# Zero rows written in another phase, a product with its operands swapped, and one rectification of four on another engine

### What is the reference?

```python
# layer 1's feed-forward part: weights in {-1, 0, 1}, hidden width 512
h = bitlinear(x, norm1_w, w1)                      # rmsnorm, round to 8 bits, product
h = act_scale * jnp.square(jax.nn.relu(h)) + act_bias
y = bitlinear(h, norm2_w, w2)

# layer 2's mixture: 8 experts of 2048 rows each, hidden width 512
h = jax.nn.relu(jnp.einsum('ecd,ehd->ech', de, fc1_w) + fc1_b)
eo = jnp.einsum('ech,ehd->ecd', h, fc2_w) + fc2_b
out = jnp.sum(gathered * (gates * w)[:, :, None], axis=1)

# layer 3's feed-forward part: an attention (causal), then a mixture of 8 experts, top 2 of them
x = x + attention(layernorm(x, ln1_scale, ln1_shift), wq, wk, wv, wo, bo)
x = x + moe_ff(layernorm(x, ln2_scale, ln2_shift), gate_w, w1, w2, w3)
```

### Which lines change?

Zeroing `regions_in` moves from l1f to l3a, behind that phase's weight loads. In l2f the second product has fc2 stationary and 512 hidden columns moving; its result has features on partitions, so VectorE adds the bias as a column, TensorE turns the sum back (4 transposes for each group, one group later), and VectorE then applies the gate; the ring of row buffers grows from 3 to 4. In l1f, VectorE rectifies the last tile of each group, ahead of its squares, and the turning and keeping of hidden tile 2 moves ahead of the inputs' on TensorE and ScalarE.

```diff
--- before.py
+++ after.py
@@ -290,7 +290,7 @@
 
 
 def attention_phase(nc, name, g, wq=None, bq=None, wk=None, bk=None, wv=None, bv=None, wo=None, bo=None,
-                    context=None, key_mask=None, score_mask=None, ln_scale=None, ln_shift=None, dense=0):
+                    context=None, key_mask=None, score_mask=None, ln_scale=None, ln_shift=None, dense=0, clears=(), zeros=None):
     tiles = g.tiles
     own = context is None
     affine = ln_scale is not None
@@ -371,6 +371,9 @@
 
             for tile, source in loads:
                 sp.dma_start(tile, source, allow_slow_non_contiguous=True).then_inc(weights_loaded, 16)
+            for rows, first, count, done in clears:
+                sp.dma_start(rows[first:first + count, :].rearrange("(p r) d -> p r d", p=P),
+                             bcast(zeros[:, :], [(0, count // P), (1, rows.shape[1])])).then_inc(done, 16)
             if not own:
                 for pair in range(RINGS // 2):
                     load(pair, 2 * pair)
@@ -937,8 +940,9 @@
     weighted_ready, top_ready, top_scaled_ready, from_int_ready, int_inv_ready, to_int_ready, act_gain_ready, rounded_ready = (
         sem(n) for n in ("weighted_ready", "top_ready", "top_scaled_ready", "from_int_ready", "int_inv_ready", "to_int_ready",
                          "act_gain_ready", "rounded_ready"))
-    inputs_turned, ints_kept, hidden_ready, relu_ready, squared_ready, activated, squares_summed = (
-        sem(n) for n in ("inputs_turned", "ints_kept", "hidden_ready", "relu_ready", "squared_ready", "activated", "squares_summed"))
+    inputs_turned, ints_kept, hidden_ready, relu_ready, last_relu_ready, squared_ready, activated, squares_summed = (
+        sem(n) for n in ("inputs_turned", "ints_kept", "hidden_ready", "relu_ready", "last_relu_ready", "squared_ready", "activated",
+                         "squares_summed"))
     mean_square_ready, hidden_scale_ready, weighted_by_pool, weighted_by_dve = (
         sem(n) for n in ("mean_square_ready", "hidden_scale_ready", "weighted_by_pool", "weighted_by_dve"))
     top2_ready, top_scaled2_ready, from_int2_ready, int_inv2_ready, to_int2_ready = (
@@ -1005,8 +1009,14 @@
             def square(group):
                 b = group.of(2)
                 wait_part(dve, squares_summed, group, STREAMS - 1, lag=2)
+                wait_part(dve, hidden_ready, group, STREAMS - 1)
+                wait_part(dve, squared_ready, group, STREAMS - 1, lag=1)
+                nc.vector.tensor_scalar(relu[:, STREAMS - 1, :], hidden_banks[STREAMS - 1], 0.0, None, ALU.max).then_inc(last_relu_ready, 1)
                 for s in streams:
-                    wait_part(dve, relu_ready, group, s)
+                    if s < STREAMS - 1:
+                        wait_part(dve, relu_ready, group, s, STREAMS - 1)
+                    else:
+                        wait_tile(dve, last_relu_ready, group)
                     nc.vector.tensor_tensor(squared[:, b, s, :], relu[:, s, :], relu[:, s, :], ALU.mult).then_inc(squared_ready, 1)
 
             def mean_squares(group):
@@ -1114,7 +1124,10 @@
                 b = group.of(2)
                 wait_tile(pe, ints_kept, group)
                 for s in streams:
-                    wait_part(pe, relu_ready, group, s, lag=1)
+                    if s < STREAMS - 1:
+                        wait_part(pe, relu_ready, group, s, STREAMS - 1, lag=1)
+                    else:
+                        wait_tile(pe, last_relu_ready, group, 1)
                     nc.tensor.matmul(hidden_banks[s], ints_T[:, b, P * s:P * s + P], w1T[:, :], start=True, stop=True).then_inc(hidden_ready, 1)
 
             def turn_hidden(group, s):
@@ -1140,10 +1153,10 @@
                 if c:
                     turn_hidden(c, 0)
                     turn_hidden(c, 1)
+                    turn_hidden(c, 2)
                 if a:
                     turn_inputs(a)
                 if c:
-                    turn_hidden(c, 2)
                     turn_hidden(c, 3)
                 if a:
                     hide(a)
@@ -1161,7 +1174,7 @@
         @block.scalar
         def _(acte):
             def rectify(group):
-                for s in streams:
+                for s in range(STREAMS - 1):
                     wait_part(acte, hidden_ready, group, s)
                     wait_part(acte, squared_ready, group, s, lag=1)
                     nc.scalar.activation(relu[:, s, :], hidden_banks[s], ACT.Relu).then_inc(relu_ready, 1)
@@ -1206,10 +1219,10 @@
                     round_hidden(c)
                     keep_hidden(c, 0)
                     keep_hidden(c, 1)
+                    keep_hidden(c, 2)
                 if a:
                     keep_inputs(a)
                 if c:
-                    keep_hidden(c, 2)
                     keep_hidden(c, 3)
 
             run_steps(acte, groups, parts, step)
@@ -2476,28 +2489,28 @@
     fc1_T = sb("fc1_T", [P, EXPERTS, chunks, P])
     fc2 = sb("fc2", [P, EXPERTS, chunks, P])
     fc1_bias = sb("fc1_bias", [P, EXPERTS, chunks])
-    fc2_bias = sb("fc2_bias", [P, EXPERTS, P])
+    fc2_bias = sb("fc2_bias", [P, EXPERTS])
     gate_T = sb("gate_T", [P, EXPERTS])
     pad_rows = sb("pad_rows", [P, tiles * 2])
     weights_loaded, gate_loaded, copied = sem("weights_loaded"), sem("gate_loaded"), sem("copied")
     loads = [(fc1_T[:, :, :, :].rearrange("p e c d -> p (e c d)"), fc1_w),
              (fc2[:, :, :, :].rearrange("p e c d -> p (e c d)"), fc2_w),
              (fc1_bias[:, :, :].rearrange("p e c -> p (e c)"), fc1_b),
-             (fc2_bias[:, :, :].rearrange("p e d -> p (e d)"), row_on_all(fc2_b, EXPERTS * P)),
+             (fc2_bias[:, :], bass.AP(fc2_b.tensor, fc2_b.offset, [[1, P], [P, EXPERTS]])),
              (pad_rows[:, :], constants["pad_rows"])]
     with nc.Block() as block:
         @block.sync
         def _(sp):
             sp.dma_start(gate_T[:, :], gate_w).then_inc(gate_loaded, 16)
             for tile, source in loads:
-                sp.dma_start(tile, source).then_inc(weights_loaded, 16)
+                sp.dma_start(tile, source, allow_slow_non_contiguous=True).then_inc(weights_loaded, 16)
             sp.wait_ge(gate_loaded, 16)
             sp.wait_ge(weights_loaded, 16 * len(loads))
     capacity_slots(ph, nc, g, sb, sem, psum, send, copied, route_T, gate_T, row_to, constants, capacity)
 
     groups = EXPERTS * capacity // width
     per_expert = groups // EXPERTS
-    BUFS, CHUNK = 3, 8
+    BUFS, CHUNK = 4, 8
     rows_sent = sem("rows_sent")
     rows_loaded = [sem(f"rows_loaded_{b}") for b in range(BUFS)]
     rows_turned = sem("rows_turned")
@@ -2506,6 +2519,7 @@
     hidden_ready = sem("hidden_ready")
     expert_ready = sem("expert_ready")
     biased_ready = sem("biased_ready")
+    answers_turned = sem("answers_turned")
     pad_found = sem("pad_found")
     index_ready = sem("index_ready")
     answers_ready = sem("answers_ready")
@@ -2581,21 +2595,28 @@
 
             def contract(n):
                 if n >= 2:
-                    pe.wait_ge(biased_ready, n - 1)
+                    pe.wait_ge(answers_ready, n - 1)
                 for c in range(chunks):
                     pe.wait_ge(hidden_ready, chunks * n + c + 1)
-                    for s in range(STREAMS):
-                        last = nc.tensor.matmul(sum_bank[n % 2][:, P * s:P * s + P], hidden_buf[:, n % 2, c, P * s:P * s + P],
-                                                fc2[:, n // per_expert, c, :], start=c == 0 and s == 0, stop=c == chunks - 1,
-                                                skip_group_check=True)
+                    last = nc.tensor.matmul(sum_bank[n % 2], fc2[:, n // per_expert, c, :], hidden_buf[:, n % 2, c, :],
+                                            start=c == 0, stop=c == chunks - 1)
                 last.then_inc(expert_ready, 1)
+
+            def turn_answers(n):
+                pe.wait_ge(biased_ready, n + 1)
+                for s in range(STREAMS):
+                    last = nc.tensor.transpose(sum_bank[n % 2][:, P * s:P * s + P], biased[:, n % 2, s, :], g.ident[:, :])
+                last.then_inc(answers_turned, 1)
 
             turn(0)
             for n in range(groups):
                 expand(n)
                 if n + 1 < groups:
                     turn(n + 1)
+                if n >= 1:
+                    turn_answers(n - 1)
                 contract(n)
+            turn_answers(groups - 1)
 
         @block.scalar
         def _(act):
@@ -2628,14 +2649,24 @@
                 dve.wait_ge(pad_found, n + 1)
                 nc.vector.tensor_tensor(answer_row[:, b, :], rows[:, b, :, P], pad_row[:, b, :], ALU.add).then_inc(index_ready, 1)
 
+            def gate_answers(n):
+                dve.wait_ge(answers_turned, n + 1)
+                nc.vector.tensor_tensor(answers[:, n % BUFS, :, :], sum_bank[n % 2].rearrange("p (s d) -> p s d", d=P),
```

(25 more changed lines are left out.)

### What does the profiler show before the change?

The page is one execution under the profiler, slowest core; times in us unless marked ns, Lnnn a source line. Parts: engine busy times, 40 slices in busy tenths (PEclk is TensorE's granted clock), DMA queues, the critical chain, the costliest instruction groups (busy, mean ns, idle before and its releaser), DMA issues. The chain is left out here.

```text
span 4151.0 us, 86882 instructions
## 1 busy us (share of the span) xinstructions
PE 3065.7 (74%) x31028; PEld 2405.3 (58%) x31028; DVE 2642.1 (64%) x7412; ACT 2099.3 (51%) x4483; POOL 1922.7 (46%) x1821
## 2 busy tenths in 40 slices
PE   5999159999934349999996109949994799733994
PEld 3787036666623238888885006737783577632553
DVE  4777766666568448888885201237777677665555
ACT  3676035555469538888883004417662566411331
POOL 3665111111134237777772474526663566476442
PEclk9999579999956569999996559979996899855997
DMA  3000023333299953333331112240000000011225
GB/s 76 14 13 7 2 81 130 130 128 128 108 159 164 154 114 99 98 104 100 98 94 47 33 51 69 72 115 13 15 12 1 4 2 2 34 46 47 65 66 157
DMA packets 276210, 295.81 MB, mean 71 GB/s; under 512 B 40918, under 2 KB 227162, under 8 KB 275290
## 3 DMA queue, kind: packets, MB, share of 16 engines
q1 hardware_dynamic: 250842, 251.81, 24.7%
q0 software_dynamic: 16640, 34.37, 2.4%
q10 hardware_dynamic: 8320, 4.19, 0.3%
HBM read 133.14 MB, written 157.16 MB: 70 GB/s over the span
## 5 line engine op out<-in xcount | busy, mean ns | idle before, releaser
L1312 POOL TENSOR_TENSOR l1x_rstd<-l1x_var_eps,minus_half 128x1 f32<-128x1 f32 x64 | 37.0, 579 | 506.0 <-DVE l1x_var_eps L1512 505.9
L2938 POOL DMA_INDIRECT regions_out<-l3e_answers,l3e_answer_row x136 | 135.7, 998 | 156.0 <-DVE l3e_answers L3070 152.5
L402 POOL TENSOR_TENSOR l3a_probs<-l3a_probs,l3a_negmax 128x1024 f32<-128x1024 f32 x64 | 121.7, 1902 | 137.4 <-DVE l3a_negmax L620 137.4
L402 POOL TENSOR_TENSOR l0x_probs<-l0x_probs,l0x_negmax 128x1024 f32<-128x1024 f32 x64 | 121.8, 1903 | 134.7 <-DVE l0x_negmax L620 134.7
L402 POOL TENSOR_TENSOR l3x_probs<-l3x_probs,l3x_negmax 128x1024 f32<-128x1024 f32 x64 | 121.8, 1902 | 134.7 <-DVE l3x_negmax L620 134.7
L2539 POOL DMA_INDIRECT rows_out<-l2f_answers,l2f_answer_row x128 | 122.8, 960 | 130.5 <-DVE l2f_answers L2637 82.8
L2983 PE MATMUL l3e_psum<-l3e_w_in,l3e_rows_T 128*128 x272 | 154.7, 651 | 19.6 <-issue 15.1
L3022 ACT ACTIVATE l3e_rows_T<-l3e_psum,l3e_ln_shift,l3e_ln_scale 128x128 f32<-128x128 f32 x136 | 62.2, 458 | 205.1 <-PE l3e_psum L2976 205.1
L1475 ACT COPY l1x_next_values<-l1x_psum 128x512 f32<-128x512 f32 x128 | 75.0, 586 | 166.1 <-PE l1x_psum L1386 166.1
L2571 PE MATMUL l2f_psum<-ident,l2f_rows 128*128 128x128 f32 x128 | 19.7, 278 | 186.5 <-DMA l2f_rows<-rows_in 186.5
L2533 POOL DMA_INDIRECT rows_in<-l2f_send,l2f_row_to x128 | 123.1, 962 | 73.5 <-issue 73.5
(11 more groups left out here) (506 smaller groups left out, 11153.1 us busy)
## 6 DMA issues: line engine op xcount, KB each, us to landing
regions_in<-zeros SPq DMA_DIRECT2D x1, 33800.0 KB, 257.9
next_keys<-l1x_next_keys SPq DMA_DIRECT2D x64, 512.0 KB, 2.6
next_values<-l1x_next_values SPq DMA_DIRECT2D x64, 512.0 KB, 2.8
l2x_keys_T<-next_keys SPq DMA_DIRECT2D x64, 512.0 KB, 4.1
l2x_values<-next_values SPq DMA_DIRECT2D x64, 512.0 KB, 3.6
l3e_rows<-regions_in SPq DMA_DIRECT2D x136, 65.0 KB
rows_in<-zeros SPq DMA_DIRECT2D x1, 8320.0 KB, 60.2
l2f_rows<-rows_in SPq DMA_DIRECT2D x32, 260.0 KB, 2.7
```

The source lines that it names most:

```text
L402: nc.gpsimd.tensor_tensor(probs[:, s, :].rearrange("p (h k) -> p h k", k=SEQ), probs[:, s, :].rearrange("p (h k) -> p h k", k=SEQ), bcast( ...
L2938: pool.indirect_dma_start(rows_out[:, :], bass.IndirectOffsetOnAxis(answer_row[:, b, :], 0), answers[:, b, :], None).then_inc(answers_sent ...
```

### What were the times without the change?

| what | value |
| --- | --- |
| median of 3 runs | 4150.5 us (4147.11 to 4159.57) |
| the profiled execution's own time | 4152.81 us |
| span in the profile | 4151.0 us |
| PE, DVE, ACT, POOL busy | 74%, 64%, 51%, 46% of the span |
| zeroing of `regions_in`, issue to landing | 257.9 us |
| l2f, 2520 to 2700 us: PE busy, granted clock | 180.00 us of 180.00, 1.00 |
| l1f, 1300 to 1320 us: ACT, DVE, PE busy, granted clock | 18.03, 15.62, 10.91 us of 20.00, 0.67 |
| no work yet in l2x, 1440 to 1480 us: PE, DVE, ACT, POOL busy; DMA | 0.00 us each; 156 to 157 GB/s |
| l3a, 3450 to 3500 us: PE busy; share of the DMA engines | 48.65 us of 50.00; 0.01 |

### What did the forecast say?

The prediction took the edits to act in three successive stages, bounded by the queued first load, a gapless TensorE and a nearly full ScalarE: 4150.5 - 48 + 18 + 14 = 4134.5 us; it predicted 4134 us, range 4117 to 4148.

### Faster or slower?

New time over old: 0.9964, so close to no change.

The changed kernel takes 4135.61 us (4132.28 to 4141.53) where the kernel before takes 4150.57 us in the same comparison: a ratio of 0.9964 (0.9953 to 0.9975), 15 us less. The profiled execution took 4139.2 us, with a span of 4137.4 us.

What follows compares the result with a forecast made beforehand.

Steps and rivals of the forecast that it cites:

- The zeros: Start of layer 2's box attention: first load no longer queued behind zeros, -48 us; writing them in the last attention costs nothing.
- The swapped product: Layer 2's mixture, second product: new form wins 1 to 2 us, 128 new transposes cost 19.7 us; +18 us.
- The forecast of 1 to 2 us for this last part: Layer 2's mixture: second product in the new form gains 1 to 2 us, 119.6 against the first product's 118.1 us.
- The ternary layer: Ternary layer: 0 to 1.5 us more in each of 16 steps, +14 us.
- The first reason: Ternary layer: VectorE waits for the last hidden tile and rectifies it (0.6 to 0.7 us) before squaring the first.
- The second reason: Ternary layer: TensorE turns a hidden tile (about 1 us) ahead of the inputs, whose turning ScalarE already awaits.
- Their effects add: Whole kernel: the three edits act in stages that follow each other, so -48, +18 and +14 us sum.

### Why was the prediction right in its sum and wrong in its terms?

The main cause of the measured 15 us is the move of the zeros, and it was worth far more than 15. With the zeros moved and nothing else, the kernel took 4097.51 us against 4154.68 us; the whole change took 4135.61 us against 4150.57. SyncE had issued 50 MB of zeros in the ternary layer, they were still being written when that layer ended, and the next phase's first load was held 48.49 us in SyncE's queue. Without the 33.8 MB it goes out in 0.33 us, and the wait between the phases falls from 62.5 to 12.5 us. The other two edits gave three quarters of it back: the ternary layer's edit 27.9 us, the swap in layer 2's mixture 9 to 10 us.

The prediction gave 4134 us, in a range of 4117 to 4148, and the time lies 2 us beside it. That closeness is luck: two of its three terms were off, one by 8 to 9 us too much and one by 14 us too little, and the errors largely cancelled. Term by term:

- **The zeros, forecast -48 us, measured -50 us in the trace: right, with its mechanism.** That writing them beside the last attention is free was right too: that attention took 390.4 us before and 389.8 us with the zeros in it (and nothing else changed), while they filled the DMA engines at about 155 GB/s.
- **The swapped product, forecast +18 us, measured +8.7 us for the phase and +9.6 us in another pair of traces: right mechanism, mis-sized.** The forecast took 19.7 us for 128 new transposes from the busy time of the 128 that were there. But each row's duration runs into the next instruction's: four transposes are written as 0.60 us and push the next instruction by 0.44. From start to start, 32 groups pay 14 us for the transposes and get 4.8 us back (3.58 to 3.43 us a product). The forecast of 1 to 2 us for this last part was too small by the same error. The period of a group, 7.45 to 7.74 us, would have given it right. The pair of traces: 564.4 us for the phase with only the zeros moved, 574.0 us with the swap as well.
- **The ternary layer, forecast +14 us at 0 to 1.5 us a step, measured +27.9 us, 1.7 us a step: right in direction and in the first of its reasons, wrong in size and in the second.** The first reason was that VectorE now waits for the last hidden tile and rectifies it before it squares the first. That is the cost: with all four tiles back on ScalarE, and the rest of the change kept, the layer took 273.6 us instead of 300.1, and with VectorE's rectification put behind its first three squares 281.1 us. The second reason, TensorE's turning of a hidden tile ahead of the inputs, costs 1.1 us in all (273.6 against 272.5 us): the time between rounding and the next rectification is 7.06 us with the new order and 7.03 with the old. ScalarE's waits only change places, 34.9 to 28.6 us for the turned inputs and 6.4 to 13.8 us for the turned hidden tiles.
- **What the forecast missed in that layer is a collision.** As ScalarE's first activation now follows the first square at once, GpSimd's weighting starts 0.05 us ahead of VectorE's fourth square. Both read SBUF, the square with two tensor inputs, and it took 1.77 us instead of 0.68. With GpSimd made to wait for the squares, they took 0.68 us on the mean and the layer 289.6 us, 10.5 us less. Before the change the weighting started 2.20 us behind the first square (1.75 us after it), when the fourth was under way, and no square took over 0.69 us. What was blocked then was a small multiplication of scales, 9.5 us in all against 2.6 in the changed kernel, so the change swapped a collision of 7 us for one of 17. The Trainium skill, SBUF — State Buffer, section Who interferes with whom, says that a DVE instruction with two SBUF inputs contends with a GpSimd instruction that reads SBUF, that the later one is blocked in full, and that `tensor_reduce` never is. This case agrees in kind: the square, the later one by 0.05 us, ended 0.55 us behind the weighting, a little less than a whole square's 0.68 us; and VectorE's reduction, which runs beside the same weightings, takes 2.27 us on the mean in every trace, before and after.
- **"Their effects add" was wrong as a rule**, though it hardly mattered for this sum. With the kernel before and the ternary layer's edit alone, the layer got 26 us longer and the kernel no slower (4151.23 us against 4154.68, ratio 0.9991, 0.9981 to 1.0001): the queue of zeros set when the next phase could start, and the longer layer only shortened the wait. The held load was let go 252.6 us after the large zeroing was issued with the layer as before, and 253.7 us after it with the longer one. The edit costs its 27.9 us only because the zeros' move uncovers it. The order of trial decides what one finds here: tried first, the ternary edit looks free.

What stays open: the kernel before took 4150.57, 4163.47 and 4154.68 us in the three comparisons, so ratios of different comparisons differ by more than their intervals. With the ternary layer undone the ratio is 0.9874, which against the whole change's 0.9964 would make the ternary edit worth 37 us; the medians (4111.0 and 4135.61 us) say 25 and the layer's lengths in the traces 28. Within a comparison, times and layers agree: beside the kernel with the ternary layer as before, GpSimd's wait stands at +18.0 us in the times and +17.1 in the layer, the rectification behind the squares at +8.3 and +8.6. I take the 28 of the layers. Whole spans agree less well (+15.9 and +13.0 us for these two), since stretches that no edit touched differ between traces with TensorE's clock: the box attention by 4 to 5 us, and the last attention took 382.7 us at a granted clock of 0.95 in the trace with GpSimd's wait, where it took 389.8 to 391.4 at 0.93 in the others. In the ternary layer the clock was 0.62 before and 0.59 after, and TensorE was busy 120.0 and 127.3 us with the same 650 products and transposes; what of this lies on the layer's path no run separates. It can't be much: with the ternary edit alone TensorE was busy 122.6 us, and the layer still took 298.6.

### What carries over to other kernels?

A large transfer that nobody waits for still holds the queue that the next phase's loads go through: look at how long the first load after it takes to issue, and put such transfers into a phase whose queue is idle and which is longer than they are. When work is moved from a full engine to another, its place in that engine's order matters as much as its length: here 0.69 us put in front of the first square cost 1.7 us a step, behind the third 0.54 us (8.6 us over 16 steps), and it must be looked at what the new timing makes run side by side. Judge an edit with every larger wait out of the way, since a wait behind it can hide its whole cost.

### What did the runs show of the hardware that was not expected?

- A VectorE product of two SBUF tensors, 0.68 us alone, took 1.77 us when it started 0.05 us after a GpSimd product of 1.27 us, so it ended 0.55 us after GpSimd's; moved apart, both had their own length again (VectorE's mean 955 to 682 ns, GpSimd's 1353 to 1274 ns). A multiplication of only 4 elements a partition suffers as well: 572 to 592 ns on the mean beside such a GpSimd product, 162 ns without.
- Zeros at about 155 GB/s, with all 16 DMA engines busy, changed neither the ternary layer beside them (272.3 us with the 33.8 MB, 272.5 us without) nor the last attention (390.4 us without, 389.8 us with).
- With fp32 on both sides at a granted clock of 1.00, a product with 128 moving columns for each weight load was 4% slower (3.58 against 3.43 us for the same columns) than one with 512: the weight loads were hidden almost whole.
